# A graph network kernel: lookups of edge weights interleaved with the sorts of the edge keys

### Which function is being tuned?

```
h = relu(layernorm(x))
tbl = alpha with row 0 set to 0                       # 201 edge types
t_et = edge types with the first two blocks of 62500 exchanged ...
alp = tbl[edge_type] + tbl[t_et]                      # weight of an edge: two lookups
x = x + segment_sum((h @ W)[src] * alp, dst) + bias
h = relu(layernorm(x))
agg = mean of edge_attr[e] over the edges e with src[e] == node
h2 = relu(concat(h, agg) @ W1 + b1) @ W2 + b2
h2 = h2 * sigmoid(h2 @ Wa + ba)
x = x + relu(concat(h, h2) @ W3 + b3) @ W4 + b4
```

### What does the change do?

Half a batch of lookups is put at every second step of the 72. The buffers of the lookups move to places that the sorts leave free, and the rows of the two directions are loaded with one transfer for several lists. The staged lists are grouped so that a batch's lists lie at one stride, and the weights go out in three pieces. TensorE sums the batch before while it multiplies the next half. GpSimd's gathers of edge_attr and SyncE's first loads no longer wait for the last preparation of the main loop. The end of the lookups no longer stands between the sorts and the main loop; the transposes of the sorted keys and the load of the weights do.

VectorE:

```diff
-            sort(2)
-            sort(3)
-            sort(4)
+            def onehots(h):
+                n, k = HALVES[h]
+                used = 16 * BATCHES[n][2]
+                dve.wait_ge(s_look[n % 2], 64 * (n // 2 + 1))
+                if h:
+                    dve.wait_ge(s_u, h * NC)
+                nc.vector.tensor_scalar(ohl[0:used, :], look8[n % 2][2 * k][0:used, :], low_p[0:used, 0:1], None,
+                                        ALU.is_equal).then_inc(s_ohl, 1)
+
+            def products(h):
+                n, k = HALVES[h]
+                used = 16 * BATCHES[n][2]
+                if n >= 2:
+                    dve.wait_ge(s_lsum, (n - 1) * NC)
+                for c, (at, size) in enumerate(CHUNKS):
+                    dve.wait_ge(s_u, h * NC + c + 1)
+                    nc.vector.scalar_tensor_tensor(prod(n, k, c)[0:used, :], look8[n % 2][2 * k + 1][0:used, at:at + size],
+                                                   low_p[0:used, 0:1], bank[(h * NC + c) % 4][0:used, 0:size],
+                                                   ALU.is_equal, ALU.mult).then_inc(s_prod, 1)
+
+            def along(j):
+
+                h = (j - 1) // 2
+                if j % 2 and h <= len(HALVES):
+                    if h:
+                        products(h - 1)
+                    if h < len(HALVES):
+                        onehots(h)
+                    else:
+                        nc.vector.memset(ring[:, :, FE:FC], 1.0).then_inc(s_ids, 1)
...
+            for part in range(2, 5):
+                sort(part, along)
```

TensorE (the same matmuls stood behind the transposes of the sorted keys):

```diff
+            for h, (n, k) in enumerate(HALVES):
+                entries(h, 0, 4)
+                if n:
+                    sums(n - 1, 4 * k, 4 * k + 2)
+                entries(h, 4, NC)
+                if n:
+                    sums(n - 1, 4 * k + 2, min(4 * k + 4, NC))
+            sums(len(BATCHES) - 1, 0, NC)
```

ScalarE, called after its copies of a sort step:

```diff
+            def look(n):
+                half, l0, lists = BATCHES[n]
+                names = (lo_n, hi_n, lo_ns, hi_ns) if half == 0 else srt
+                for k in range(4):
+                    act.dma_start(look8[n % 2][k][0:16 * lists, :],
+                                  bass.AP(names[k], FROM[n][0] * SB, [[FROM[n][1] * SB, lists], [0, 16], [1, SB]])
+                                  ).then_inc(s_look[n % 2], 16)
...
+            def along(j):
+
+                if j == 0:
...
+                    look(0)
+                    look(1)
+                n, part = divmod(j - 8, 4)
+                if 0 <= n < len(BATCHES):
+                    weights(n, 2 * part, min(2 * part + 2, NC))
+                    if part == 3:
+                        store_weights(n)
+                n, part = divmod(j - 7, 4)
+                if part == 0 and 0 <= n and n + 2 < len(BATCHES):
+                    act.wait_ge(s_prod, (2 * n + 2) * NC)
+                    look(n + 2)
```

GpSimd and SyncE, what their main loops wait for:

```diff
-            gp.wait_ge(s_ids, 2)
-            gp.wait_ge(s_run0, 1)
+            gp.wait_ge(s_ids, 3)
...
-            sp.wait_ge(s_alp, J)
-            sp.wait_ge(s_run0, 1)
+            sp.wait_ge(s_lsum, NC * len(BATCHES))
+            sp.wait_ge(s_ktc, J)
```

More of the change, by code:

```diff
@@ L260, in gnn_program, with prod, alp_row @@
         ohl = area[:, 6400:9600]
-        prod = [area[:, 9600 + k * 3200:12800 + k * 3200] for k in range(2)]
-        alp_row = [area[0:8, 16000 + k * 3200:19200 + k * 3200] for k in range(2)]
+        def prod(n, k, c):
+            at, size = CHUNKS[c]
+            if n % 2 == 0:
+                return area[:, (9600, 22400)[k] + at:(9600, 22400)[k] + at + size]
+            if k and c > 4:
+                return area[:, 20864 + at - 5 * 512:20864 + at - 5 * 512 + size]
+            return kept[:, k * SB + at:k * SB + at + size]
+        def alp_row(lists, c0, c1):
+            a0, a1 = CHUNKS[c0][0], CHUNKS[c1][0] + CHUNKS[c1][1]
+            if c1 < 4:
+                return alp_pk[0:lists, a0:a1]
+            if c0 == 4 and c1 == 4:
+                return alp_st[0:lists, 0:512]
+            return area[0:lists, 21504 + a0 - 2560:21504 + a1 - 2560]
         alp_list = area[0:NPK, 22400:25600]
@@ L490, in packed @@
             return out_dims, size
-        BATCHES = [(half, b, min(8, n - b)) for half, n in ((0, NST), (1, NPK)) for b in range(0, n, 8)]
+        BATCHES, FROM = [], []
+        for m, r in enumerate(STAGED):
+            l0 = sum(times(x) for x in STAGED[:m])
+            for v in range(0, times(r), 8):
+                BATCHES.append((0, l0 + v, min(8, times(r) - v)))
+                FROM.append((v * PER + r, PER))
+        for l0 in range(0, NPK, 8):
+            BATCHES.append((1, l0, min(8, NPK - l0)))
+            FROM.append((l0, 1))
         CHUNKS = [(c, min(512, SB - c)) for c in range(0, SB, 512)]
+        NC = len(CHUNKS)
+        HALVES = [(n, k) for n in range(len(BATCHES)) for k in range(2)]
+        ROW_PIECES = [(0, 3), (4, 4), (5, 6)]
+        assert NC == 7
         block = ctx.enter_context(nc.Block())
@@ L697, in _, with entries, sums @@
                                     ).then_inc(s_dt, 1)
+            def entries(h, c0, c1):
+                n, k = HALVES[h]
+                used = 16 * BATCHES[n][2]
+                pe.wait_ge(s_ohl, h + 1)
+                for c in range(c0, c1):
+                    at, size = CHUNKS[c]
+                    n_u = h * NC + c
+                    if n_u >= 4:
+                        pe.wait_ge(s_prod, n_u - 3)
+                    nc.tensor.matmul(bank[n_u % 4][0:used, 0:size], table[0:used, 0:used],
+                                     ohl[0:used, at:at + size], start=True, stop=True).then_inc(s_u, 1)
+            def sums(n, c0, c1):
+                lists = BATCHES[n][2]
+                used = 16 * lists
+                for c in range(c0, c1):
+                    size = CHUNKS[c][1]
+                    n_s = n * NC + c
+                    pe.wait_ge(s_prod, (2 * n + 1) * NC + c + 1)
+                    if n_s >= 4:
+                        pe.wait_ge(s_lrow, n_s - 3)
+                    for k in range(2):
+                        last = nc.tensor.matmul(bank[4 + n_s % 4][0:lists, 0:size], lists8[0:used, 0:lists],
+                                                prod(n, k, c)[0:used, :], start=k == 0, stop=k == 1)
+                    last.then_inc(s_lsum, 1)
+            pe.wait_ge(s_dtc, J)
+            pe.wait_ge(s_tabl, 16 * 8 * 3)
+            for h, (n, k) in enumerate(HALVES):
[6 more added lines that the diff above has]
+            sums(len(BATCHES) - 1, 0, NC)
             end, b = SORT_END[4]
-            pe.wait_ge(s_dtc, J)
             pe.wait_ge(s_sort, end)
@@ L711, in _ @@
             pe.wait_ge(s_ktc, J)
[L712 to L735, removed]
+            pe.wait_ge(s_ap, 16 * (1 + NSP))
             for k in range(J):
@@ L958, in _ @@
             act.wait_ge(s_const, 12)
-            nc.scalar.activation(IO[:, 0:W2], iota_f[:, 0:W2], ACT.Copy).then_inc(s_iota, 1)
             act.wait_ge(s_lh, 2)
@@ L962, in _, with weights, store_weights @@
             nc.scalar.activation(hi8, t2_l, ACT.Copy).then_inc(s_lh8, 1)
+            def look(n):
[5 more added lines that the diff above has]
+                                  ).then_inc(s_look[n % 2], 16)
+            def weights(n, c0, c1):
+                for c in range(c0, c1):
+                    n_s, lists = n * NC + c, BATCHES[n][2]
+                    act.wait_ge(s_lsum, n_s + 1)
+                    if c == 0 and n:
+                        act.wait_ge(s_alpd[0], 16 * len(ROW_PIECES) * n)
+                    nc.scalar.activation(alp_row(lists, c, c), bank[4 + n_s % 4][0:lists, 0:CHUNKS[c][1]], ACT.Copy
+                                         ).then_inc(s_lrow, 1)
+            def store_weights(n):
+                half, l0, lists = BATCHES[n]
+                act.wait_ge(s_lrow, (n + 1) * NC)
+                for c0, c1 in ROW_PIECES:
+                    a0, a1 = CHUNKS[c0][0], CHUNKS[c1][0] + CHUNKS[c1][1]
+                    act.dma_start(alp_d[half][l0:l0 + lists, a0:a1], alp_row(lists, c0, c1)
+                                  ).then_inc(s_alpd[0], 16)
+            def along(j):
+                if j == 0:
+                    act.wait_ge(s_lhst, 16 * 8)
+                    act.wait_ge(s_srtst, 16 * N_SRTST)
+                    act.wait_ge(s_dstf, 1)
+                    look(0)
[9 more added lines that the diff above has]
+                    look(n + 2)
             for n, (k, lower, alone, at, b, keys, tags) in enumerate(STAGES):
@@ L1046, in _ @@
                                          ACT.Copy).then_inc(s_alone, 1)
+                if n >= SORT_END[1][0]:
+                    along(n - SORT_END[1][0])
+            for j in range(SORT_END[4][0] - SORT_END[1][0], 4 * len(BATCHES) + 8):
+                along(j)
             by_rank = id_f.rearrange("p (q k g) -> p g q k", g=G, k=J)
@@ L1052, in _ @@
                                      ACT.Copy).then_inc(s_ktc, 1)
[L1055 to L1082, removed]
```

(30 more changed lines are left out.)

### Where does the old version spend its time?

One profiled execution on the slowest core, in us unless ns is written; L12 is line 12 of the kernel. 1 busy time (PEld: TensorE's weight loads), 2 busy tenths in 40 slices (PEclk: granted clock), 3 DMA queues, 4 the chain that ended last, 5 costly groups with the idle time before them and its releaser, 6 DMA issues.

```text
span 5975.3 us, 119514 instructions
## 1 busy us (share of the span) xinstructions
PE 4466.5 (75%) x33449; PEld 4144.7 (69%) x33449; DVE 4292.9 (72%) x9612; ACT 1855.2 (31%) x4192; POOL 4205.4 (70%) x4047
## 2 busy tenths in 40 slices
PE   0000000028869999999999999999999999999998
PEld 0000000003329999999999999999999999999997
DVE  4999968975537677767677776767777777767774
ACT  3343323211112333333333333333333333333333
POOL 0688888887117777777777777777777777777774
PEclk9999999999979999999999999999999999999998
DMA  4222232245327777776777777676777768677773
GB/s 123 84 69 70 71 116 92 80 117 163 94 65 229 203 201 216 202 220 182 208 213 200 218 203 219 181 221 197 201 219 198 220 192 224 185 202 215 201 227 88
DMA packets 661133, 1020.24 MB, mean 171 GB/s; under 512 B 156178, under 2 KB 462608, under 8 KB 658303
## 3 DMA queue, kind: packets, MB, share of 16 engines
q1 hardware_dynamic: 477458, 753.56, 39.2%
q0 software_dynamic: 124800, 204.64, 16.8%
q10 hardware_dynamic: 58154, 53.66, 3.5%
HBM read 935.90 MB, written 72.96 MB: 169 GB/s over the span
## 4 chain that ended last, share of the span: by engine, by line
PE 67%; DVE 10%; issue 4%; ACT 3%; POOL 2%; ACTq 2%; DMA 1%; DVEq 0%; SPq 0%; POOLq 0%
PE bank L768 27%; PE bank L785 15%; PE bank L754 10%; PE bank L721 3%; PE bank L729 3%; DVE area L1340 3%; PE bank L827 2%; PE bank L814 2%; POOL area L672 2%; DVE area L1517 1%; DVE area L1339 1%; DVE area L1349 1%; DVE area L1347 1%; PE bank L807 1%; PE bank L806 1%
## 5 line engine op out<-in xcount | busy, mean ns | idle before, releaser
L672 POOL DMA_INDIRECT area<-in_edge_attr,idx_b x3125 | 3062.5, 980 | 1040.9 <-issue 894.1
L1517 DVE TENSOR_SCALAR area<-bank,rel_t,alp_t 128x224 f32<-128x224 f32 (+1 forms) x3125 | 1285.8, 477 | 743.4 <-PE bank L785 739.3
L768 PE MATMUL bank<-area 128*128 128x128 f32 x14476 | 1721.2, 278 | 3.6 <-DMA area<-h_d 3.5
L768 PEld LDWEIGHTS bank<-area 128*128 128x128 f32 x14476 | 1675.5, 194 | 6.2 <-DMA area<-h_d 3.9
L657 POOL DMA_INDIRECT area<-h_d,src_st x775 | 1105.5, 1426 | 416.8 <-issue 235.9
L785 PE MATMUL bank<-area 128*128 128x224 f32 (+1 forms) x6250 | 1162.2, 334 | 0.0
L785 PEld LDWEIGHTS bank<-area 128*128 128x128 f32 x6250 | 1039.5, 191 | 5.6
L754 PE MATMUL bank<-area 128*97 128x128 f32 x6250 | 805.2, 277 | 86.6 <-issue 46.3
L1496 DVE TENSOR_SCALAR area<-area,win_p 128x640 f32<-128x640 f32 (+1 forms) x1410 | 675.0, 534 | 212.0 <-PE bank L768 204.8
L754 PEld LDWEIGHTS bank<-area 128*97 128x97 f32 x6250 | 731.5, 168 | 94.7 <-issue 85.4
L696 PE MATMUL bank<-ident,area 125*128 125x125 f32 x25 | 6.1, 434 | 1053.3 <-DVE area L1387 1051.7
(11 more groups left out here) (162 smaller groups left out, 4500.7 us busy)
## 6 DMA issues: line engine op xcount, KB each, us to landing
area<-h_d SPq DMA_DIRECT2D x2162, 192.0 KB
area<-rows_d SPq DMA_DIRECT2D x470, 320.0 KB
area<-in_edge_attr,idx_b POOLq DMA_INDIRECT x3125
gat_d<-area SPq DMA_DIRECT2D x155, 320.0 KB, 2.4
area<-gat_d SPq DMA_DIRECT2D x155, 320.0 KB
area<-h_d SPq DMA_DIRECT2D x188, 256.0 KB
area<-sorted ACTq DMA_DIRECT2D x376, 50.0 KB
area<-h_d,src_st POOLq DMA_INDIRECT x775
```

What stands on the lines that cost most here:

```text
L672: gp.indirect_dma_start(ring[:, j, 0:FE], None, edge_attr_96[:, :], bass.IndirectOffsetOnAxis(ap=idx_b[b][:, j:j + 1], axis=0)).then_inc(s ...
L768: last = nc.tensor.matmul(GB[half][:, kk * P:(kk + 1) * P], ohs[q % 2][:, at:at + P], hwin[q][:, at_win(q, k) + c, :], start=c == 0, stop= ...
L1517: last = nc.vector.tensor_scalar(ohd[par][:, k, 0:wide], IO[:, 0:wide], rel_t[b][:, j:j + 1], alp_t[b][:, j:j + 1], ALU.is_equal, ALU.mult)
```

### What were the times without the change?

| | before |
|---|---|
| time of the profiled execution | 5977.1 us |
| its span | 5975.3 us |
| TensorE matmuls, busy | 4466.5 us (75%) |
| VectorE, busy | 4292.9 us (72%) |
| GpSimd, busy | 4205.4 us (70%) |
| ScalarE, busy | 1855.2 us (31%) |

### What was predicted before the run?

The prediction took VectorE, about 442 us against TensorE's 371 us, to bound the interleaved sorts and lookups. Its terms, -433 + 212 + 25 - 12 + 10 = -198 us, gave 5777 us, range 5745 to 5830.

### Faster or slower?

New time over old: 0.9661, so faster.

| | before | after |
|---|---|---|
| median | 5975.22 us (5973.88 to 5977.3, 4 runs) | 5771.72 us (5770.89 to 5778.2, 4 runs) |
| span of the profiled execution | 5975.3 us | 5770.4 us |

The ratio is 0.9661, 95% interval 0.9649 to 0.9672: 3.4% faster, some 203 us.

What follows compares the result with a forecast made beforehand.

Steps and rivals of the forecast that it cites:

- time freed between the sorts' end and the load of the weights: Between sorts' end (1290) and load of the lookups' results (1734): of 444 us, 433 go, about 11 us of transposes stay.
- VectorE's lookups moved into the sorts: In the sorts of edge_attr's keys: VectorE's own 151.7 + 60.6 = 212 us of lookups move in, ending them that much later.
- cold start and single waits: In the interleaved sorts and lookups: 25 us added, since TensorE fits with only a sixth of slack.
- load of the weights stretched: At the load before the main loop (27.65 us): it may stretch by 10 us, since gathers now run beside it.
- unpacking under the load, first windows loaded early: Before the main loop: ids unpacked under the load of the weights, first windows loaded before the loop asks, -12 us.
- staging by GpSimd late: Before the main loop: staging gathers end near 1530 us, just ahead of the new start near 1580 us; no cost added.
- main loop from its first windowed matmul on: The main loop behind the change: untouched, should only start earlier; no term in the sum.
- VectorE bounds the stretch: In the interleaved sorts and lookups: about 442 us of VectorE against 371 us of TensorE, so TensorE fits.
- The way to slower: Interleaved stretch: TensorE at half clock, 371 us become some 740, end about 6050 us; slower by over 0.2%: 0.04.
- The step that failed: GpSimd's staging before the main loop: gathers end near 1530 us, staying just ahead of the new start near 1580 us.

### Why was the prediction right?

**The main cause.** The lookups had TensorE and VectorE wait for each other while the sorts before them left TensorE idle. Interleaved, VectorE has sort steps to do while TensorE multiplies, so 443 us between the sorts' end and the load of the weights shrank to 9 us, and the sorts grew by only 217 us. (Some 18 us of the 443 were the unpacking of the sorted ids, which now lies under the load.) The number that shows it: VectorE's products waited 149.3 us in the kernel before, 22.4 us in the changed one, and 199.8 us when the same new lookups were put behind the sorts. There the kernel took 5968.76 us, 0.9984 of the time before, against 0.9661 interleaved. The form of the lookups (sums one batch behind, loads for several lists at once) is worth next to nothing by itself, even with the early release of GpSimd and SyncE; where they stand is what pays.

**The sum, term by term.** The prediction was 5777 us, a gain of 198; measured were 5771.72. The first windowed matmul is the main loop's first picking of rows out of a loaded window of h.

| term | predicted | measured in the traces |
|---|---|---|
| time freed between the sorts' end and the load of the weights | -433 us | -433 us (442.7 to 9.2) |
| VectorE's lookups moved into the sorts | +212 us | +201 us busy (78.2 + 62.9 + 60.2) |
| cold start and single waits | +25 us | +16 us (sorts' end 1290.9 to 1507.8, less the 201) |
| load of the weights stretched | +10 us | +4 us (28.0 to 32.4) |
| unpacking under the load, first windows loaded early | -12 us | -4 us (from the load to the first windowed matmul, without the wait for the staging) |
| staging by GpSimd late | 0 | +15 us |
| main loop from its first windowed matmul on | 0 | -4 us |

The measured terms make -205 us, and the spans differ by 204.9. Two terms came out worse than predicted, by 23 us together (the staging and the early loads), and four better, by 30 us (VectorE's lookups, the single waits, the load of the weights and the main loop). That they nearly cancelled is luck: the total was nearer than its parts.

**VectorE bounds the stretch, with little slack.** The prediction set 442 us of VectorE against 371 us of TensorE. From 1100 to 1500 us VectorE was busy 371 and TensorE 363 of 400 us. In a run with half of the sums left out, 85 us of TensorE's work, the sorts ended only 13 us earlier.

**The way to slower did not come.** It had TensorE held at the half clock by gaps between bursts. The granted clock of the stretch was 0.95, that is the 2.4 GHz level nearly throughout; only at the start, 1060 to 1100 us, was it 0.66, behind sorts that left TensorE idle:

```profile
1060.00:1100.00 40.00, 17.30 (x26) 7.12 (x27) 29.48 (x34) 5.05 (x18) 32.08 (x27) 0.66 0.52 167
1100.00:1200.00 100.00, 90.47 (x210) 28.19 (x209) 93.92 (x106) 22.34 (x64) 82.32 (x59) 0.95 0.48 138
```

**The step that failed.** The prediction had the staging (GpSimd's gathers of the staged lists) end near 1530 us, where it ended in the kernel before, just ahead of the new start. It ended at 1571 us and held the last preparation of the main loop for 15 us. The reason is on GpSimd: its gathers were issued slower beside a busy VectorE. With the new lookups put behind the sorts and VectorE half idle, 145 were issued from 1300 to 1500 us; in the changed kernel 229 from 1100 to 1500 us, so 115 in 200. The first loads, released early, stood behind the same staging, so of the predicted 12 us only 4 came at the start. The release paid elsewhere: with its waits put back the kernel took 5788.66 us, some 13 us more. There GpSimd's first gather of edge_attr started 10.5 us later and TensorE's waits in the first lists grew from 27.3 to 41.6 us; but only 5.4 of the 10.5 us were the wait put back, the rest a staging that ended later for a reason that stays open. With three of the 31 staged lists left out the kernel took 5757.57 us, some 18 us less: the first windowed matmul came only 3 us earlier, and the rest was gained in the first lists of the main loop, where TensorE waited 1.8 us for gathers of edge_attr instead of 10.3.

### What carries over to other kernels?

Two stages on the same engine are worth interleaving when one of them waits for a second engine that the other leaves idle. Count the moved work at its full busy time on the shared engine and only the waits and the second engine's time as gained. Then ask what else ran in the shadow of the removed stage: here a staging that had some 240 us to spare (its last store ended at 1532 us, the main loop's first loads began at 1770) became part of the path, and it became slower by the very overlap.

### What did the hardware show?

The issue of one of GpSimd's gathers took 0.94 us with VectorE idle (1536 to 1556 us in the changed kernel) and far more beside some of VectorE's operations. The timeline of the changed kernel, 1521 to 1531 us:

```profile
1521.16 3.39 DVE L1533 TENSOR_TENSOR kept<-kept,group_f 128x3100 int32<-128x3100 int32 x1
1521.55 3.82 POOL L686 DMA_INDIRECT area<-h_d,src_st  x1 [0.30 <-issue]
...
1527.90 3.41 DVE L1540 TENSOR_REDUCE over<-kept 128x1 f32<-128x3125 f32 x1
1528.99 0.94 POOL L686 DMA_INDIRECT area<-h_d,src_st  x1 [0.30 <-issue]
1530.24 0.95 POOL L686 DMA_INDIRECT area<-h_d,src_st  x1 [0.30 <-issue]
```

Beside the tensor_tensor of 3.39 us the gather lasts 3.82 us, until 0.8 us after that has ended; beside a tensor_reduce of the same length two gathers run at 0.94 and 0.95 us. Over 690 to 1800 us the gathers' mean was 1398 ns, and over 690 to 1900 us in the kernel before 1318 ns; for 516 gathers that makes some 41 us, about the 38 us by which the last gather of the staging came later (1566.4 instead of 1528.1 us).

The Trainium skill, "SBUF — State Buffer", section "Who interferes with whom", says that a VectorE instruction with two inputs in SBUF contends with a GpSimd instruction that reads SBUF, and that on trn2 a tensor_reduce never contends. The trace agrees with both (3.82 and 0.94 us), if the issue of a gather, which takes its indices from SBUF, counts as such a read. The same section tells of a probe in which tensor_tensor did not stall DMAs, and infers the reason; for the gathers here the measured 3.82 us decides otherwise.

The load of the weights took 28.0 us alone, in the kernel before. In the changed kernel, where it is split into two transfers, it took 32.4 us beside the staging; how much of the 4 us is the split and how much the staging is not shown. Where GpSimd's gathers of edge_attr and SyncE's first loads ran beside it, TensorE waited 51 us for it in two runs (51.0 and 51.5 us) instead of 32.7. Releasing those early is not free.
